# Second layer's experts: VectorE copies each tile's weight matrices to fixed buffers, and TensorE reads those

### Which function is being tuned?

```python
x = hidden_states.reshape(-1, d)                    # 1024 x 256
scores = jax.nn.softmax(x @ gate_w, axis=-1)
topk_w, topk_idx = jax.lax.top_k(scores, 2)
comb = comb.at[jnp.arange(T)[:, None], topk_idx].add(topk_w)
g = jax.nn.silu(jnp.einsum('td,edh->teh', x, w_gate)) * jnp.einsum('td,edh->teh', x, w_up)
routed = jnp.einsum('teh,ehd,te->td', g, w_down, comb)
```

### What was edited?

Before a tile's up product, VectorE reads the tile's expert number and copies that expert's 704 columns of gate and up into one of two buffers in `h_sb`, and its 512 columns of down into one of four buffers in `wall`. It does so two tiles ahead, behind the gate of the tile in between; the first two tiles are copied before the first gate. TensorE takes both matrices from these buffers, waits for `w1_staged` and `w2_staged`, and reads no expert number in this layer. The first layer is as before.

```diff
--- before.py
+++ after.py
@@ -180,6 +180,7 @@
 
         w1_now = [h_sb[:, 4 * i:4 * i + 4, :].rearrange("p b d -> p (b d)") for i in range(2)]
         gs = [carve(176) for _ in range(2)]
+        gu_now = [h_sb[:, 4 * i:4 * i + 4, :].rearrange("p b d -> p (b d)")[:, 0:704] for i in range(2)]
         logits = sb("logits", [P, B, 16])
         top = sb("top", [P, B, 8])
         topi = sb("topi", [P, B, 8], U32)
@@ -226,6 +227,9 @@
         sh_T = [wall[:, at1 + 1408 + 384 * i: at1 + 1408 + 384 * (i + 1)] for i in range(2)]
         x_tiles = wall[:, at1 + 2176: at1 + 2176 + D * MOE[1]["tiles"]].rearrange("p (t d) -> p t d", d=D)
 
+        at_d = at1 + 2176 + D * MOE[1]["tiles"]
+        dn_now = [wall[:, at_d + 512 * i: at_d + 512 * (i + 1)] for i in range(TU)]
+
         at_c = 6 * 2048
         kpad = wall[0:HC, at_c:at_c + P - 1 + LC]
         d_col = wall[0:HC, at_c + 384:at_c + 385]
@@ -248,7 +252,7 @@
         for L in range(2):
             mn = ("logit_done logit_copied top_done prob_exp hot_done rank_done cnt_done places_done "
                   "rows_done slot_done "
-                  "experts_found w1_staged xT_done xT_copied w1_done sil_done act_done hT_done hT_copied "
+                  "experts_found w1_staged w2_staged xT_done xT_copied w1_done sil_done act_done hT_done hT_copied "
                   "w2_done y_done combined").split()
             m = {n: sem(f"moe{L}_{n}") for n in mn}
             m["xin"] = [sem(f"moe{L}_xin{p}") for p in range(XB if L == 0 else 2)]
@@ -711,19 +715,40 @@
                 dve.tensor_tensor(act_h[p][:, 0:176], gs[p], bk(p)[:, 176:352], ALU.mult
                                   ).then_inc(m["act_done"], 1)
 
-            def step(t, p, first=False, last=False):
+            def stage_weights(t, k):
+
+                e = dve.value_load(et[0:1, t:t + 1] if isinstance(t, int) else et[0:1, bass.ds(t, 1)],
+                                   min_val=0, max_val=E - 1)
+                if not (isinstance(t, int) and t < 2):
+                    dve.wait_ge(m["w1_done"], t - 1)
+                dve.tensor_copy(gu_now[k % 2], moe_w[1][:, bass.ds(e, 1), 0:704].rearrange("p o n -> p (o n)")
+                                ).then_inc(m["w1_staged"], 1)
+                if not (isinstance(t, int) and t < TU):
+                    dve.wait_ge(m["w2_done"], t - TU + 1)
+                dve.tensor_copy(dn_now[k % TU], moe_w[1][:, bass.ds(e, 1), 704:1216].rearrange("p o n -> p (o n)")
+                                ).then_inc(m["w2_staged"], 1)
+
+            def step(t, k, first=False, left=9):
+                p = k % 2
                 hT_copy(t, p, first)
-                if not last:
+                if left > 1:
                     gate(t + 1, 1 - p, first and p == 0)
-
+                if left > 2:
+                    stage_weights(t + 2, k + 2)
+
+            dve.wait_ge(m["experts_found"], 1)
+            dve.wait_ge(S["lay1_in"], 48)
+            dve.wait_ge(S["h_out"], 16 * 8)
+            stage_weights(0, 0)
+            stage_weights(1, 1)
             gate(0, 0, True)
             for t in range(TU):
-                step(t, t % 2, t < 2)
+                step(t, t, t < 2)
             with dve.Fori(1, n // TU) as i:
                 for k in range(TU):
-                    step(TU * i + k, k % 2)
+                    step(TU * i + k, k)
             for t in range(n - 3, n):
-                step(t, t % 2, last=(t == n - 1))
+                step(t, t % TU, left=n - t)
 
         def combine(dve, L, lo, hi):
 
@@ -1182,7 +1207,7 @@
                 col = et[0:1, t:t + 1] if isinstance(t, int) else et[0:1, bass.ds(t, 1)]
                 return pe.value_load(col, min_val=0, max_val=E - 1)
 
-            def up(t, e, p, first=False):
+            def up(t, p, first=False):
 
 
                 pe.wait_ge(m["xT_copied"], t + 1)
@@ -1197,9 +1222,9 @@
                                             xTs[p][:, P * c:P * (c + 1)], start=(c == 0), stop=(c == KD - 1))
                     ins.then_inc(m["w1_done"], 1)
                     return
+                pe.wait_ge(m["w1_staged"], t + 1)
                 for c in range(KD):
-                    ins = pe.matmul(bk(p)[:, 0:W], xTs[p][:, P * c:P * (c + 1)],
-                                    weights[:, bass.ds(e, 1), W * c:W * (c + 1)].rearrange("p o n -> p (o n)"),
+                    ins = pe.matmul(bk(p)[:, 0:W], xTs[p][:, P * c:P * (c + 1)], gu_now[p][:, W * c:W * (c + 1)],
                                     start=(c == 0), stop=(c == KD - 1))
                 ins.then_inc(m["w1_done"], 1)
 
@@ -1220,28 +1245,30 @@
                     pe.wait_ge(m["hT_copied"], (t + 1) * 2)
                 if not first:
                     pe.wait_ge(m["y_done"], t - 1)
+                if L == 1:
+                    pe.wait_ge(m["w2_staged"], t + 1)
                 for c, r in enumerate(rows):
                     w0 = KD * W + D * c
-                    ins = pe.matmul(bk(6 + p)[:, 0:D], hidden[p][0:r, P * c:P * (c + 1)],
-                                    weights[0:r, bass.ds(e, 1), w0:w0 + D].rearrange("p o n -> p (o n)"),
+                    w2 = (weights[0:r, bass.ds(e, 1), w0:w0 + D].rearrange("p o n -> p (o n)") if L == 0
+                          else e[0:r, D * c:D * (c + 1)])
+                    ins = pe.matmul(bk(6 + p)[:, 0:D], hidden[p][0:r, P * c:P * (c + 1)], w2,
                                     start=(c == 0), stop=(c == len(rows) - 1))
                 ins.then_inc(m["w2_done"], 1)
 
             def step(t, i, k, first=False, left=9):
 
                 p = k % 2
-                e_up = expert(t + 1) if left > 1 and L == 1 else None
-                e_down = expert(t)
+                e_down = expert(t) if L == 0 else dn_now[k % TU]
                 if L == 1:
                     turn_h(t, p, first)
                 if left > 1:
-                    up(t + 1, e_up, 1 - p, first and p == 0)
+                    up(t + 1, 1 - p, first and p == 0)
                 if left > 2:
                     turn_x(t + 2, i, k + 2)
                 down(t, e_down, p, first)
 
             turn_x(0, 0, 0, True)
-            up(0, expert(0) if L == 1 else None, 0, True)
+            up(0, 0, True)
             turn_x(1, 0, 1, True)
             for t in range(TU):
                 step(t, 0, t, t < 2)
```

### What did one profiled run look like?

How to read it: one execution, slowest core, us unless ns; L and a number is a source line. 1 busy time by engine, 2 the same in 40 slices (tenths; PEclk the granted TensorE clock), 3 DMA queues, 4 the chain that set the end, 5 groups by cost and what they waited for, 6 DMA issues and landing times.

```text
span 564.8 us, 8299 instructions
## 1 busy us (share of the span) xinstructions
PE 450.5 (80%) x2522; PEld 301.7 (53%) x2523; DVE 253.0 (45%) x705; ACT 173.5 (31%) x341; POOL 162.3 (29%) x163
## 2 busy tenths in 40 slices
PE   4992485988998751999999997659969798999970
PEld 1471152544554440899999995224437575555540
DVE  2293561666664348111111110789984711222224
ACT  0220052666666610333333331010003113344420
POOL 1100000000000102266666655248700076223330
PEclk9995586999999975699999999859975989999995
DMA  9939788458300198122222222953111034111116
GB/s 288 191 61 137 124 315 219 66 84 224 55 15 2 38 371 350 41 66 76 65 74 73 66 66 76 387 222 51 32 37 39 0 106 99 44 41 46 44 49 223
DMA packets 42481, 64.45 MB, mean 114 GB/s; under 512 B 24731, under 2 KB 35387, under 8 KB 41019
## 3 DMA queue, kind: packets, MB, share of 16 engines
q1 hardware_dynamic: 33670, 49.35, 31.1%
q0 software_dynamic: 5184, 14.16, 8.6%
q10 hardware_dynamic: 3600, 0.59, 0.6%
HBM read 50.50 MB, written 13.39 MB: 113 GB/s over the span
## 4 chain that ended last, share of the span: by engine, by line
PE 64%; DVE 12%; DMA 9%; issue 6%; ACT 3%; SPq 2%; ACTq 1%; POOL 1%; DVEq 0%; POOLq 0%
PE st_ps L1225 13%; PE bank L1196 11%; PE bank L1376 6%; PE bank L1201 5%; PE st_ps L1260 4%; DMA wall<-msplit 3%; PE st_ps L1360 3%; DVE mx L798 2%; PE bank L1281 2%; PE st_ps L1177 2%; PE bank L1296 2%; DMA parts<-results 2%; ACT wall L1038 2%; PE bank L1212 2%; DMA wall<-q_parts_by_row 1%
## 5 line engine op out<-in xcount | busy, mean ns | idle before, releaser
L1225 PE MATMUL st_ps<-wall,parts 128*128 (+1 forms) x340 | 86.8, 387 | 0.7 <-DVE parts L704 0.7
L443 POOL DMA_INDIRECT results<-parts,dst_row x54 | 52.8, 978 | 92.3 <-ACT parts L991 92.3
L1225 PEld LDWEIGHTS st_ps<-wall,parts 128*128 128x128 f32 (+1 forms) x340 | 58.8, 191 | 13.5 <-issue 8.6
L1196 PEld LDWEIGHTS bank<-parts,h_sb 128*128 128x128 f32 x496 | 63.4, 201 | 3.3 <-ACT parts L972 1.8
L1196 PE MATMUL bank<-parts,h_sb 128*128 128x128 f32 x496 | 64.1, 285 | 1.0 <-ACT parts L972 1.0
L683 DVE COPY h_sb<-wall 128x1024 f32 x31 | 21.5, 694 | 92.3 <-PE bank L1196 91.2
L798 DVE TENSOR_REDUCE mx<-bank 128x2 f32<-128x448 f32 x64 | 38.1, 620 | 43.9 <-PE bank L1334 43.5
L1360 PE MATMUL st_ps<-wall 118*128 118x256 bf16 x256 | 44.7, 281 | 16.4 <-DMA wall<-msplit 14.5
L437 POOL DMA_INDIRECT parts<-rows,src_row x31 | 42.9, 1385 | 27.6 <-DVE src_row L668 18.5
L477 POOL COPY v_buf<-v_all 128x128 f32 (+1 forms) x8 | 2.3, 290 | 144.4 <-PE bank L1376 116.5
L925 ACT ACTIVATE hT<-st_ps 128x256 f32<-128x256 f32 x32 | 11.7, 383 | 102.2 <-PE st_ps L1100 102.0
(11 more groups left out here) (172 smaller groups left out, 729.3 us busy)
## 6 DMA issues: line engine op xcount, KB each, us to landing
wall<-in_w_moe SPq DMA_DIRECT2D x3, 4096.0 KB, 16.0
wall<-in_w_moe SPq DMA_DIRECT2D x1, 4864.0 KB, 17.1
wall<-in_w_moe SPq DMA_DIRECT2D x2, 2048.0 KB, 7.4
parts<-results SPq DMA_DIRECT2D x16, 256.0 KB, 5.0
wall<-k_parts_by_row SPq DMA_DIRECT2D x8, 384.0 KB
rows<-h_sb SPq DMA_DIRECT2D x8, 256.0 KB, 5.1
wall<-kernels_with_d SPq DMA_DIRECT2D x16, 128.0 KB, 3.2
wall<-in_q_rows SPq DMA_DIRECT2D x3, 512.0 KB
```

The lines of the kernel that those rows point to most:

```text
L443: pool.indirect_dma_start(yd[:, :], bass.IndirectOffsetOnAxis(dst_row[:, t:t + 1], 0), y_sb[p], None).then_inc(m["stored"][p], 16)
L1196: ins = pe.matmul(bk(p)[:, P * i:P * (i + 1)], w1_now[p][:, w0:w0 + P], xTs[p][:, P * c:P * (c + 1)], start=(c == 0), stop=(c == KD - 1))
L1225: ins = pe.matmul(bk(6 + p)[:, 0:D], hidden[p][0:r, P * c:P * (c + 1)], weights[0:r, bass.ds(e, 1), w0:w0 + D].rearrange("p o n -> p (o n) ...
```

### How long did it take before?

| what | value |
|---|---|
| time, median of 3 runs | 560.38 us (558.84 to 562.96) |
| profiled execution, its time | 566.62 us |
| profiled execution, its span | 564.8 us |
| TensorE matmul busy | 450.5 us (80%) |
| VectorE busy | 253.0 us (45%) |
| ScalarE busy | 173.5 us (31%) |
| GpSimd busy | 162.3 us (29%) |
| second layer's first `up` to its last `down` | 478.15 to 547.89 us |

### What did the forecast say?

The prediction took TensorE, nearly always busy, to bound the second layer's 23 expert tiles. It summed 560.4 - 1.8 (loop gain) + 0.2 (start) to about 558.8 us, range 551.5 to 565.

### What happened to the run time?

Slower: a run takes 1.4% more time than it did.

The changed kernel takes 570.04 us (median of 4 runs, 567.55 to 571.35), the kernel before 561.67 us in the runs beside it (median of 4, 558.84 to 565.17). The ratio is 1.0136, with a 95% interval of 1.0094 to 1.0177: the change makes the kernel slower by 5 to 10 us. The forecast was 558.8 us, with a range up to 565.

What follows compares the result with a forecast made beforehand.

Steps and rivals of the forecast that it cites:

- The step that failed: Second layer's expert tiles: a late hidden copy is still covered by the next up projection, with 0.5 us left on VectorE.
- The room on VectorE: After the gate in second-layer expert tiles: VectorE idles 1.38 us, leaving 0.5 us for reading the expert number.
- The rival to the other side: Expert tiles: number reading and register waits delay the hidden copy, 0.4 us over 23 tiles, 569.6 us; slower by over 1% 0.16.
- The size of the copies: VectorE's two added copies a tile: 0.48 and 0.35 us, estimated by length from the 1024-element copy's 694 ns.
- The gain in the loop: TensorE's expert loop, four turns: at most 2.5 us recoverable from register work and the turn; 1.8 us counted.
- The rival to the faster side: Down projections: 0.33 us gap belongs to the expert number; 22 with loop's 2.5 us give 550.6 us; faster by over 1% 0.17.
- The start: Four copies ahead of the first gate: may lose a few tenths; 0.2 us added in the sum.

### Why was the prediction wrong?

The main cause: each up product in the changed kernel waits for a weight copy that VectorE makes only behind the gate of the preceding tile and the reading of the expert number, which keeps the copy 0.51 us from the gate's end in the loop. That makes the tile a ring of up product, silu, gate, reading and copy, and it turns in 3.33 us where TensorE's own work takes 2.83 us. From the first transposes on, 21 of the 22 up products wait for this copy in the trace, 5.1 us of TensorE's idle time in all. The delay is larger than this idle time, since an undisturbed up product begins 0.17 us before the modelled end of the transposes ahead of it: 0.26 + 0.17 = 0.43 us for a tile of the loop. With VectorE's readings and copies moved ahead of the gate, nothing else changed, the experts' stage took 64.45 us instead of 74.45 us, and the kernel 561.75 us (0.9946 of the kernel before, 0.991 to 0.9982) instead of 570.04 us (1.0136, 1.0094 to 1.0177). With the copies left behind the gate but made one tile earlier, into four gate and up buffers instead of two, the stage took 64.54 us.

- **The step that failed: which product wants the copies first.** The prediction set VectorE's added work against 1.38 us of idle time and asked only whether the copy of the hidden rows would still reach the down product in time. It did: in a tile of the loop it began 0.80 us after its transposes (0.48 to 0.56 us before) and ended 0.90 us before the down product began. The deadline that counts was never worked out: "two tiles ahead" is said of VectorE's index, but TensorE makes the up product one tile ahead of the down product, and right behind the transposes that wait for the gate. In that tile of the changed kernel TensorE's order leaves 0.75 us from the gate's end at 501.91 to about 502.66, where an up product 0.27 us behind the transposes at 502.39 would begin; reading, copy and hand-over took until 503.09, 1.18 us. The 0.43 us missing, and 0.07 us more in the up product itself (1.42 us against 1.35 us; its first weight load starts 0.03 us ahead of it instead of 0.10 us), are the step from 2.83 to 3.33 us.
- **The room on VectorE was read at its widest.** The 1.38 us belong to the loop's turn; between most tiles of the kernel before VectorE idles 0.96 us there:

```profile
507.62 0.29 DVE L703 COPY parts<-bank 128x128 f32<-128x128 f32 x1 [0.96 <-PE bank L1212]
```

Reading and both copies take 1.37 us from the gate's end (501.91 to 503.28), so they do not fit into that. The hidden copy is late for it, and the next up product covers that, as the prediction held.
- **The rival to the other side had the right cost but the wrong victim.** It said that the reading of the number and the waits would make VectorE late with the hidden copy, 0.4 us a tile, 569.6 us. The size for a tile is near the 0.5 us measured, but it was the weight copy that came late. That its total is near the measured 570.04 us is partly luck, since it leaves out what TensorE saves. With the reading taken out (every tile using expert 0, so that the choice of expert is left out) the stage took 64.44 us and the kernel 560.7 us: the reading is the part that does not fit.
- **The size of the copies was underestimated.** Scaled by length from the 1024-element copy they were put at 0.48 and 0.35 us; they took 0.53 and 0.42 us. This alone does not make the kernel slower: with the reading taken out, the gate and up copy, 0.52 us there and still behind the gate, was done in time.
- **The gain in the loop was undersized.** The prediction gave 2.5 us as the most that TensorE could save by reading no expert number, and counted 1.8 us because the loop's turn stays. Where the copies come in time, the stage takes 64.45 us against 67.51 us before, 3.1 us less, and the step is 2.83 us at the loop's turn too. So the 0.27 to 0.33 us of idle time at the turn did not belong to the turn itself, which all these kernels keep, but to TensorE's register work. With the gate and up copy undone, so that TensorE reads one number for each tile instead of two, the stage takes the same 64.44 us. Whether the reading or the addressing by it was the dearer half is not separated.
- **The rival to the faster side was rightly set aside.** It gave the 0.33 us ahead of each tile's 48-row weight load to the expert number. This gap stands 23 times in the kernel before, in the changed one and in all those made from it, with or without a reading on TensorE.
- **The start was put slightly too dear.** The prediction gave 0.2 us to the four copies ahead of the first gate. From the last product of the shared expert to the first transposes of the hidden rows there were 475.08 to 480.38 us before and 471.23 to 476.58 us after, 5.30 and 5.35 us.

The Trainium skill's page "Perfetto Trace Analysis", section "Optimization Strategies", advises to optimize the engines that block the critical path when the matmul engine waits for others. The trace agrees that the wait on another engine is what cost the time, and shows that this engine need not be a busy one: VectorE was busy 48% of the span, and every up product but one in this stage waited for it.

In the balance, the late copy costs 74.45 - 64.45 = 10.0 us of the stage, and what TensorE saves gives back 3.1 us of it; the 6.9 us left are the loss in the trace, within the 5 to 10 us of the timed runs.

### What carries over to other kernels?

Count how far ahead a copy is made in the order of the engine that uses it, from the last event that the copy stands behind, not in the index of its loop. Idle time of the copying engine says nothing of that; what must fit is everything between that event and the use, with the reading of any register in it. Where it does not fit, moving the copy ahead of the wait, or one tile earlier with more buffers, adds no work and here returned the whole loss.

### What did the runs show of the hardware that was not expected?

- In the changed kernel, reading one number from SBUF into a register held VectorE's sequencer for 306 ns (median of 23), and the register arithmetic behind it for up to 190 ns more. In a tile of the loop it began only when the gate had started (501.67 after 501.57), so it did not run while VectorE still waited for ScalarE. On TensorE the same reading took a median of 302 ns in the kernel before (77 readings in both layers, 46 of them in this one), and in the first unrolled tiles it was hidden: the step there was 2.83 to 2.84 us.
- With the copies ahead of the gate, they meet GpSimd's scatter, and either of the two can be the one that gets longer (POOL is GpSimd):

```profile
499.51 1.12 POOL L447 DMA_INDIRECT results<-parts,dst_row  x1 [1.95 <-ACT parts L1016]
...
499.98 0.53 DVE L724 COPY h_sb<-wall 128x704 f32 x1 [0.37 <-issue]
...
502.25 0.97 POOL L447 DMA_INDIRECT results<-parts,dst_row  x1 [1.62 <-ACT parts L1016]
...
502.82 0.72 DVE L724 COPY h_sb<-wall 128x704 f32 x1 [0.38 <-issue]
```

Twelve gate and up copies that began 0.46 to 0.48 us after a scatter kept their 0.53 us, and those scatters took 1.10 to 1.13 us instead of 0.97. Eight that began 0.57 to 0.69 us after one took 0.60 to 0.72 us, those scatters kept 0.97 us, and all eight copies ended 1.29 to 1.30 us after the scatter's start. That is as if each of the eight had stood still until 0.76 us after that start (an estimate, 1.29 less the 0.53 us of an undisturbed copy). The Trainium skill's page "SBUF — State Buffer", section "Who interferes with whom", says that of a VectorE copy in a two-port mode and a GpSimd instruction the later one is blocked fully until the first ends. By the recorded spans it is not so here, since a copy ran beside a scatter at its full pace; it would fit if a scatter needs the ports in a part of its span alone. No run here shows which part, nor in which mode these copies run, and spans on GpSimd are rough.
